# Four feed-forward stages of a transformer stack: fp32 products replaced by three float32r passes of split operands

## The diff under test

The four networks compute each fp32 product as three float32r products. Both operands are split in a *head* (the value rounded to float32r) and a *tail* (the value less its head), and head·head, tail·head and head·tail are added in PSUM; tail·tail is dropped.

- The tokens are split once, in `router_probs` (or `walk_trees`): heads on ACT behind its exponential, tails on POOL (`take_heads`, `take_tails`). POOL also clears the gate table, which is now 128 rows deep, as are the selection matrices.
- The hidden values are split unit by unit inside `mlp`: head on ACT (a copy), tail on DVE (a subtraction). The output product runs three units behind the hidden product.
- The weights are no longer resident. A ring of 2 (or 3) groups holds raw weights, with rings of heads and tails beside it; SP fetches the next group when its place is free, ACT and DVE split it in pieces of 128x256, one for every four units.
- The order is now expert by expert and in it quarter by quarter, with all four quarters' outputs in four PSUM banks; h_ps has 2 banks. The three calls of `b3f` are one. The output bias is split in three bf16 parts (in `to_part_rows`, `to_rows`) and added first, by three bf16 products for each quarter and net. The widening on ACT, the fp32 copies of `to_rows` and `add_tokens` are gone; `b0m` adds to flat directly.

```diff
+def take_heads(act, src, parts, headed):
+    for q in range(QUARTERS):
+        act.activation(parts.head[:, cols(q, QW)], src[:, cols(q, QW)], ACT.Copy).then_inc(headed, 1)
+    act.wait_ge(headed, QUARTERS)
+
+def take_tails(pool, src, parts, headed, tailed):
+    for q in range(QUARTERS):
+        pool.wait_ge(headed, q + 1)
+        pool.tensor_tensor(parts.tail[:, cols(q, QW)], src[:, cols(q, QW)],
+                           parts.head[:, cols(q, QW)].bitcast(F32), ALU.subtract).then_inc(tailed, 1)
+    pool.wait_ge(tailed, QUARTERS)
...
+    units = [(g, i, c) for g in range(n_groups) for i in range(QUARTERS) for c in range(per)]
...
+    for g in range(n_groups):
+        for c in range(per):
+            at = 0 if g == 0 else (g - 1) * n_inside + (1 if per == 1 else lag * (c + 1))
+            pieces.setdefault(at, []).append((g, c))
...
             def _(sp):
+                for g in range(ring, n_groups):
+                    sp.wait_ge(S.w_tailed, per * (g - ring + 1))
+                    sp.dma_start(raw[:, g % ring], array[:, g]).then_inc(staged[g % ring], 16)
+                    if g == ring:
+                        for to, array_ in fetch:
+                            sp.dma_start(to, array_).then_inc(S.fetched, 16)
...
                 def hidden_product(u):
+                    if gated[u] and c == 0:
+                        k = gate(u)
+                        if k >= 2:
+                            pe.wait_ge(S.scaled, per * (k - 1))
+                        pe.matmul(g_ps[:, k % 2], groups[g].select, gates[:, tokens(i)], start=True,
+                                  stop=True).then_inc(S.g_ready, 1)
+                    if i == 0:
+                        pe.wait_ge(S.w_tailed, per * g + c + 1)
+                    if u >= 2:
+                        pe.wait_ge(S.h_done, u - 1)
+                    for n, (a, b) in enumerate(((w.head, src.head), (w.tail, src.head),
+                                                (w.head, src.tail))):
+                        ins = pe.matmul(h_ps[:, u % 2], a[:, g % ring, 0, c], b[:, tokens(i)],
+                                        start=(n == 0), stop=(n == 2))
...
                 def output_product(u):
+                    pe.wait_ge(S.headed, u + 1)
+                    pe.matmul(y_ps[:, i], w.head[:, g % ring, 1, c], out.head[:, u % 4], start=opened,
+                              stop=False)
+                    pe.matmul(y_ps[:, i], w.tail[:, g % ring, 1, c], out.head[:, u % 4], start=False,
+                              stop=False)
+                    pe.wait_ge(S.tailed, u + 1)
+                    pe.matmul(y_ps[:, i], w.head[:, g % ring, 1, c], out.tail[:, u % 4], start=False,
+                              stop=last).then_inc(S.y_added, 1)
...
             def _(act):
+                for u, (g, i, c) in enumerate(units):
                     act.wait_ge(S.h_ready, u + 1)
+                    act.activation(to, h_ps[:, u % 2], func, **kw).then_inc(S.h_done, 1)
+                    if u:
+                        head(u - 1)
+                        weight_heads(u)
...
             def _(dve):
+                for u, (g, i, c) in enumerate(units):
                     if gated[u]:
                         dve.wait_ge(S.h_done, u + 1)
+                        dve.wait_ge(S.g_ready, gate(u) + 1)
+                        dve.tensor_tensor(scaled[:, u % 3], hidden[:, u % 2], g_ps[:, gate(u) % 2],
+                                          ALU.mult).then_inc(S.scaled, 1)
+                    if u:
+                        tail(u - 1)
+                        weight_tails(u)
+                    if u >= lag + 1:
+                        store(u - lag - 1)
...
-            mlp(nc, K, "b0m", flat, moe, chunks, ACT.Silu, gates, 12, b2[:], add=False,
-                select_from=short)
-            add_tokens(nc, flat[:], moe[:])
+            mlp(nc, K, "b0m", parts, weights.stock, groups, ACT.Silu,
+                [Names(dst=flat, add=True, bias=bias[:, 0])], gates)
```

More of the change, by code:

```diff
@@ L260, in _, with bias_parts, to_rows @@
                 dve.wait_ge(S.counted, experts + 2)
-def to_rows(nc, K, name, table, rows, dst, short=None):
+def bias_parts(chain, dve, bias, parts, rest):
+    for n in range(bias.shape[1]):
+        split_parts(chain, dve, bias[:, n], [parts[:, n, i] for i in range(3)], rest[:])
+def to_rows(nc, K, name, table, rows, short, bias, parts):
     with ExitStack() as ctx:
@@ L319, in _ @@
                             S.split)
+                if bias is not None:
+                    bias_parts(chain, dve, bias, parts, bias_rest)
                 for q in range(QUARTERS):
@@ L324, in _ @@
                 dve.wait_ge(S.copied, QUARTERS)
[L326 to L359, removed]
@@ L360, in mlp @@
     with ExitStack() as ctx:
         M = Memory(nc, ctx)
[L362 to L368 removed]
+        w = two_parts(M, f"{name}_w", [P, ring, 2, per, P])
@@ L392, in hidden_product @@
[L392 to L395, removed]
-                def output_product(u):
[L398 to L411, removed]
@@ new lines, in hidden_product @@
+                    if u >= 2:
[4 more added lines that the diff above has]
+                                        start=(n == 0), stop=(n == 2))
+                    ins.then_inc(S.h_ready, 1)
+                def output_product(u):
+                    g, i, c = units[u]
+                    net = groups[g].net
+                    opened = opens[g] and c == 0
+                    if opened and net:
+                        pe.wait_ge(S.stored, QUARTERS * (net - 1) + i + 1)
+                    if opened and nets[net].bias is not None:
+                        for n in range(3):
+                            pe.matmul(y_ps[:, i], nets[net].bias[:, n], gates[:, tokens(i)],
+                                      start=(n == 0), stop=False)
+                        opened = False
+                    last = closes[g] and c == per - 1
+                    pe.wait_ge(S.headed, u + 1)
[6 more added lines that the diff above has]
+                              stop=last).then_inc(S.y_added, 1)
@@ L445, in _, with weight_tails @@
-                for u, (i, c) in enumerate(units):
+                def weight_tails(u):
+                    for g, c in pieces.get(u, ()):
+                        dve.wait_ge(S.w_headed, per * g + c + 1)
+                        if g >= ring:
+                            dve.wait_ge(S.y_added, n_inside * (g - ring + 1))
+                        dve.tensor_tensor(w.tail[:, g % ring, :, c], raw[:, g % ring, :, c],
+                                          w.head[:, g % ring, :, c].bitcast(F32), ALU.subtract) \
+                            .then_inc(S.w_tailed, 1)
```

329 lines of the change are left out of this document (197 added, 132 removed).

## The program it belongs to

```python
hid = jax.nn.silu(jnp.einsum('nd,edf->enf', flat, up_w) + up_b[:, None, :])
all_out = jnp.einsum('enf,efd->end', hid, down_w) + down_b[:, None, :]
sel = jnp.take_along_axis(jnp.swapaxes(all_out, 0, 1), top1_i[:, None, None], axis=1)[:, 0, :]
```

## Where the time went without the edit

| | us |
|---|---|
| median of 3 runs | 4167.7 (4161.5 to 4170.2) |
| span of the profiled execution, first to last instruction | 4165.0 |
| `b0m` network, from its first gate product to the next stage's first product | 130.0 |
| `b0f` | 82.3 |
| `b1f` | 273.0 |
| `b3f`, three calls | 242.1 |

### One profiled run, no edit

The page is one execution under the profiler, slowest core; times in us unless marked ns, Lnnn a source line. Parts: engine busy times, 40 slices in busy tenths (PEclk is TensorE's granted clock), DMA queues, the critical chain, the costliest instruction groups (busy, mean ns, idle before and its releaser), DMA issues. The chain is left out here.

```text
span 4165.0 us, 100395 instructions
## 1 busy us (share of the span) xinstructions
PE 3679.8 (88%) x40425; PEld 1981.5 (48%) x40425; DVE 2754.1 (66%) x5335; ACT 2222.5 (53%) x4121; POOL 1359.7 (33%) x613
## 2 busy tenths in 40 slices
PE   7979778888859986999999999999999976998998
PEld 3343333333334443666666666666666652224335
DVE  5943447777733348787777778778788747884335
ACT  3323136777723334766667676666676733553222
POOL 3710011211100004676566576666666610000000
PEclk9979878999969997999999999999999987998999
DMA  1000037777520001322322322322322212000000
GB/s 51 0 1 0 1 108 239 238 233 228 189 84 3 0 0 41 100 60 56 98 57 61 94 61 61 94 59 58 95 61 61 58 37 83 24 24 1 0 0 11
DMA packets 169276, 284.20 MB, mean 68 GB/s; under 512 B 36573, under 2 KB 71743, under 8 KB 166375
## 3 DMA queue, kind: packets, MB, share of 16 engines
q1 hardware_dynamic: 168540, 277.53, 22.7%
q10 hardware_dynamic: 268, 0.19, 0.0%
HBM read 102.61 MB, written 74.45 MB: 43 GB/s over the span
## 5 line engine op out<-in xcount | busy, mean ns | idle before, releaser
L2194 POOL TENSOR_TENSOR b2f_norm<-b2f_norm,b2f_minus_half 128x16 f32<-128x16 f32 x192 | 554.9, 2911 | 277.4 <-DVE b2f_norm L2535 277.4
L2184 POOL TENSOR_TENSOR b2f_q<-b2f_q,b2f_q_part 128x1024 f32<-128x1024 f32 x96 | 228.0, 2375 | 840.1 <-DVE b2f_q_part L2525 840.1
L1622 ACT ACTIVATE b1a_weights<-b1a_b_ps 128x512 f32<-128x512 f32 x512 | 277.2, 596 | 39.8 <-PE b1a_b_ps L1547 37.8
L1737 DVE TENSOR_REDUCE b1a_tops<-b1a_a_ps 128x1 f32<-128x512 f32 (+3 forms) x512 | 244.7, 502 | 19.5 <-PE b1a_a_ps L1503 17.9
L2534 DVE TENSOR_REDUCE b2f_norm<-xn 128x16 f32<-128x1024 f32 x192 | 234.2, 1220 | 13.7 <-ACT xn L2418 6.5
L2477 ACT ACTIVATE b2f_v_rows<-b2f_q_ps 128x1024 f32<-128x1024 f32 x96 | 98.3, 1024 | 263.7 <-PE b2f_q_ps L2256 153.7
L2427 ACT ACTIVATE b2f_prob<-b2f_odd_ps,b2f_bias,b2f_norm 128x64 f32<-128x64 f32 x768 | 232.7, 447 | 9.1 <-DVE b2f_bias L2551 7.9
L1454 POOL TENSOR_SCALAR b1a_k_op<-b1a_k_op,b1a_extra 128x1024 bf16<-128x1024 bf16 x32 | 90.6, 2845 | 447.4 <-DMA b1a_k_op<-part_copies 409.3
L1622 ACT ACTIVATE b3a_weights<-b3a_b_ps 128x512 f32<-128x512 f32 (+3 forms) x384 | 161.4, 502 | 137.1 <-PE b3a_b_ps L1557 135.8
L2427 ACT ACTIVATE b2f_prob<-b2f_even_ps,b2f_bias,b2f_norm 128x64 f32<-128x64 f32 x768 | 232.6, 451 | 2.3 <-DVE b2f_bias L2551 2.3
L2187 POOL TENSOR_TENSOR b2f_k<-b2f_k,b2f_k_part 128x1024 f32<-128x1024 f32 x96 | 227.2, 2366 | 0.9 <-DVE b2f_k_part L2525 0.9
(11 more groups left out here) (478 smaller groups left out, 8496.1 us busy)
## 6 DMA issues: line engine op xcount, KB each, us to landing
b2f_values<-b2f_v_rows SPq DMA_DIRECT2D x1534, 64.0 KB
position_scratch<-b1a_e_sb SPq DMA_DIRECT2D x128, 512.0 KB, 3.9
b1a_band<-position_scratch SPq DMA_DIRECT2D x128, 384.0 KB
b2f_wqkv<-in_b2f_wqkv SPq DMA_DIRECT2D x6, 1536.0 KB, 7.5
b2f_turn<-in_c_rotary SPq DMA_DIRECT2D x6, 1024.0 KB, 8.2
part_copies<-b1a_parts SPq DMA_DIRECT2D x12, 256.0 KB
b2f_wo<-in_b2f_wo SPq DMA_DIRECT2D x6, 512.0 KB, 9.3
part_copies<-b3a_parts SPq DMA_DIRECT2D x12, 256.0 KB
```

The costliest lines, as they stand in the source:

```text
L1622: act.activation(weights[:, s % P_RING, c, lo:QW], b_room(s, c)[:, lo:QW], ACT.Exp).then_inc(S.exps_ready, 1)
L1737: ins = dve.tensor_reduce(out, src, AX_X, ALU.max)
L2184: pool.tensor_tensor(G.q[:, g % 2], G.q[:, g % 2], G.q_part[:], ALU.add) \
L2194: pool.tensor_tensor(part, part, G.minus_half[:, 0:HEADS], ALU.pow) \
```

## Forecast, written ahead of the run

PE's passes were taken to bound the four networks: 489 + 32 (ends) + 10 (slips) = 532 us against 727.4, -195; +13.5 (router stages) and +2 (prologue) make -180, so 3988 us; own range 3960 to 4015, wide range 3958 to 4075.

## On the chip

The kernel now needs 3.9% less time.

The changed kernel takes 4003.6 us (median of 4 runs, 3999.9 to 4004.9) where the kernel before takes 4168.9 in the same comparison (4 runs, 4161.5 to 4171.9): a ratio of 0.9613, 95% interval 0.9595 to 0.9631, 165 us less. The span of its profiled execution is 3998.2 us, 166.8 less than before. The prediction had 180 less and 3988 us; the measured time is 16 us above that and inside the forecast's own range of 3960 to 4015.

The account below looks back on a forecast made before the run.

Parts of the forecast that it names:

- What bounds the kernel: Four networks: PE's passes bound them, with PE busy for all but 2 to 5 us of each window.
- A pass costs 0.215: Networks: a float32r product of 512 columns is a single pass of 0.215 us, as in bf16.
- an fp32 record of 0.43: Rival, networks: a float32r product costs an fp32 record, 0.43 us, giving 4416 us; chance 0.08.
- A gate product loses its 0.3 us through 128 rows: Networks: a gate product's extra 0.3 us comes from its 12 to 48 rows; at 128 rows it costs 0.215.
- ACT and DVE keep up: Networks: ACT needs 1.23 us a unit and DVE 1.31, under PE's 1.34 in b0m and b1f.
- The slips of 0.03 a unit: Networks: 0.03 us added per unit for slips between three closely matched engines, 10 us in all.
- The rival by which DVE sets the pace: Networks: DVE instructions that wait for another engine do not overlap, 1.55 us a unit; 4030 us, chance 0.15.
- Ends of a stage: Each network: first weight split 0.9 us, slow clock 4, work after the last product 3.2; 32 us for four.
- Router stages: router_probs: tails on POOL end each stage later, +4.5 us three times, +13.5 (up to 25).
- The prologue: Before the first product: about 0.5 MB more of selection matrices to load, +2 us.
- The weight stream: Networks: fetching weights group by group costs nothing; a late piece would stall all three engines once.
- The low end of the wide range: 3958 us: no slips and POOL tails as costed, 3975, less 15 for prologue and clock costed too high.

Follow-up runs that it names:

- four passes: Changed kernel without the two of a unit's six passes that multiply weight or hidden-product tails by heads, using the weights' tails; 3928.9 us, ratio 0.9426.
- bf16 pieces: Changed kernel with every head and tail (tokens, hidden values, weights) stored as bf16 instead of float32r; 3974.9 us, ratio 0.9511.
- early heads: Changed kernel with ACT taking the tokens' heads before the exponential in router_probs, 4001.2 us; also combined with bf16 storage (3967.3) and with two passes dropped (3918.5).

## Review

### Why it came out so, step by step

**What bounds the kernel.** Right: PE's passes did, and after the change they still do. Leaving a third of them out (four passes) gave 78 us at once, until DVE took over.

**A pass costs 0.215.** The mechanism is right (one pass, not an fp32 record of 0.43), and the size is 5% low: it measured 0.227. This is the term of the sum that was mis-sized most. 2040 passes x 0.012 = +24 us. The bf16 pieces took back just that. The Trainium skill ("FP8 and Floating Point Precision", TensorE Precision Notes) counts four passes for true fp32, and the rows agree: 0.86 us is four times 0.215. For reduced precision it tells of a truncated read and gives no number of passes; that it is one is shown by the rows here, to within 12 ns.

**A gate product loses its 0.3 us through 128 rows.** Right, shown from both sides: 53 us gained in the kernel before, 52 lost in the networks of the changed one. It costs 0.25 beside float32r rather than 0.215: +6 us. That going from one type to the other is free was read from fp32 and bf16 and doesn't quite hold beside float32r.

**ACT and DVE keep up.** Right. Durations are 0.69 and 0.62 on ACT, 0.69 and 0.685 on DVE, as taken from the earlier trace rows, and DVE's floor is 1.29 us a unit (forecast 1.31). The slips of 0.03 a unit didn't happen: the period without a gate is 1.36, six passes and nothing more, -10 us. PE was slower than forecast, 1.36 and not 1.29, so the margin was wider than costed, but that isn't the reason. With bf16 pieces PE had just the forecast pace, and there the networks take 501.2 us, 11.9 more than 2276 passes of 0.215, against 11.3 more than the passes of the changed kernel: no slips either. The term was put in as a caution, and no run shows it. The rival by which DVE sets the pace isn't borne out: 0.60 us from start to start held in the four passes, where each instruction needs one of ACT's, and behind an instruction that had waited for ACT, too, as in `b3f` of the changed kernel (rows below). The Trainium skill ("VectorE: DVE Perf Modes", The DRAIN you can't avoid) has a DVE instruction start when the pipe of the one before is empty, which would need the sum of the durations, 1.37 us and more; it also lets one that is not held start earlier, and the 0.60 us agree with that.

```profile
3760.24 0.69 DVE L560 TENSOR_TENSOR b3f_scaled<-b3f_hidden,b3f_g_ps 128x512 f32<-128x512 f32 x1 [0.32 <-ACT b3f_hidden L519]
...
3760.84 0.69 DVE L550 TENSOR_TENSOR b3f_out_tail<-b3f_scaled,b3f_out_head 128x512 fp32r<-128x512 f32 x1
```

**Ends of a stage.** Forecast 32 us. What is left of 546.3 after 2040 x 0.227, 176 x 0.25 and 60 x 0.22 is 26. The first weight piece delays the first product by 0.9 us, as forecast, and passes then are nearly twice as far apart as later (0.43 us); in `b0m`:

```profile
277.17 1.33 ACT L495 ACTIVATE b0m_w_head<-b0m_raw 128x256 fp32r<-128x256 f32 x4 [13.47 <-PEq L42]
277.62 1.43 DVE L532 TENSOR_TENSOR b0m_w_tail<-b0m_raw,b0m_w_head 128x256 fp32r<-128x256 f32 x4 [1.36 <-ACT b0m_w_head L495]
278.10 0.79 PE L457 MATMUL b0m_h_ps<-b0m_flat_head,b0m_w_head 128*128 128x512 f32 x1 [3.73 <-DVE b0m_w_tail L532]
...
279.54 0.63 PE L457 MATMUL b0m_h_ps<-b0m_flat_head,b0m_w_head 128*128 128x512 f32 x1
...
279.97 0.63 PE L457 MATMUL b0m_h_ps<-b0m_flat_head,b0m_w_tail 128*128 128x512 f32 x1
```

The missing 6 us are the clock. The forecast took 4 us for each network from a granted clock of 0.50 in the first 8 us of `b3f`. In the changed kernel the first 8 us of the four networks have 0.60, 0.74, 0.77 and 0.62 (first number behind POOL's):

```profile
277.16:285.16 8.00, 7.06 (x20) 4.80 (x22) 5.50 (x11) 7.23 (x13) 0.00 (x0) 0.60 0.23 66
433.09:441.09 8.00, 6.57 (x21) 4.29 (x23) 4.16 (x8) 5.84 (x10) 0.00 (x0) 0.74 0.12 29
1198.05:1206.05 8.00, 6.90 (x23) 4.79 (x25) 5.50 (x11) 7.01 (x14) 0.00 (x0) 0.77 0.64 199
3735.22:3743.22 8.00, 7.06 (x20) 4.48 (x22) 3.93 (x7) 4.53 (x9) 0.00 (x0) 0.62 0.07 22
```

At these clocks 8 us lose 3.2, 2.1, 1.8 and 3.0 us against full speed, an estimate of 10 us in place of 16. The price was taken from the one network, of the four in the kernel before, whose start had the lowest clock: the others had 0.73, 0.70 and 0.64 in their first 8 us.

**Router stages.** Forecast +13.5, measured +13.4 (5.0, 5.1, 3.3) by the windows above, which hold other stages, too. From the first logit product to the network the kernel before took 28.2, 30.7 and 59.4 us and the changed one 33.0, 35.0 and 62.8: +12.5. POOL's last tail ends 4.8, 3.6 and 4.8 us behind DVE's last instruction; 4.5 was forecast. A tail of 512 columns lasts 1.26 us and starts 1.23 to 1.30 us behind the one before; 1.19 was forecast from the earlier trace rows. Clearing the gates (1.80 us, and in `b1f` as much again for a row of ones) is hidden under the logits, and in `walk_trees` all of POOL's work is.

**The prologue.** Forecast +2. The first product starts at 9.59 instead of 8.75, +0.8; the whole first stretch came out 3.2 us shorter, which is no effect of the change: the same code took 4 to 4.5 us more in the profiles where PE's pace doubled late, as it did in that of the kernel before. It and the +3.9 us of the later blocks nearly cancel; that the rest of the program came to +14.4 with +15.5 forecast is in part luck, too.

**The weight stream** was costed at nothing and is nothing.

The sum: +24 (passes) + 6 (gates) - 10 (slips) - 6 (ends) = +14 in the networks, and -1 elsewhere: 13 us less gained than forecast. That 30 us of underpriced passes show as only 14 is luck: the slips and the clock were priced too high by the other 16. The low end of the wide range, 3958, mixes span and median; taken from the median, its own terms give 3963. Nothing hangs on it.

### What to carry to other kernels

In this kernel, stages bound by TensorE in fp32 gained from split operands. Such a stage gains as long as the two engines that make the pieces have their own floor below PE's: count passes times 0.227 us for 512 columns (0.215 in bf16), and for DVE 0.60 us from start to start for each 128x512 fp32 instruction, not its duration. Look at shallow products among deep ones first; making a table 128 rows deep was worth 0.30 us for each product and a third of the gain. Put new work of a slow engine where the stage still waits for something else: the tails at the end of the router stages cost 12.5 us, and moving four copies up gave 11 to 13 back.

### What was not expected of the hardware

- A float32r product of 128x128 by 128x512 takes 0.227 us in a row of them, one in bf16 0.215, with the same instructions around them. Twice as many products of half the columns add 0.009 us each, so most of the difference goes with the product and not with its columns. At the lower of the two clocks it is gone: in the first us of `b0m` the starts are 0.43 us apart in float32r (279.54 and 279.97 above) and in bf16 (283.20 and 283.63 in the run with bf16 pieces). Why isn't shown.
- A bf16 product of 16 rows between float32r ones adds 0.55 us to the unit (1.91 against 1.36), where one of 128 rows adds 0.25.
- While POOL worked on the tails, the last DVE product of the softmax (L251, both inputs in SBUF) was stretched: in `b1f` to 0.63, 0.50 and 1.09 us in the three profiles with early heads, where it takes 0.29 otherwise, and in `b0f` of the changed kernel itself to 1.44 instead of 0.42. The DVE instructions just ahead of it, with one input in SBUF or in PSUM, kept their 0.25 to 0.29 us among the same tails in `b1f`. That it is the two inputs in SBUF that matter is suggested by this, not shown.
- Profiles of the same code differ by up to 5.1 us in the first 47 us, where PE's pace doubles at 13 to 14 us or only after 20, and by up to 13 in blocks 2 and 3, for which no cause was looked for. Differences of 0.1 to 0.2% of such a kernel have to be shown in the stage where they arise.
